# Scales of the second int8 matrix taken ahead of the last quotient, and bias additions held until z is rounded

### What does this kernel compute?

```python
x = x + _wkv(w, u, _layernorm(x), ctx_2048)            # stage A, time mixing
# stage B and the start of stage C: z = _layernorm(x)
def _quant_per_tensor(x):
    scale = jnp.maximum(jnp.max(jnp.abs(x)) / QMAX, EPS)
    return (jnp.clip(jnp.round(x / scale), -QMAX, QMAX).astype(jnp.int8), scale)
def _quant_per_channel(w):
    scale = jnp.maximum(jnp.max(jnp.abs(w), axis=1) / QMAX, EPS)
    return (jnp.clip(jnp.round(w / scale[:, None]), -QMAX, QMAX).astype(jnp.int8), scale)
def _dyn_quant_linear(x, w, b):
    qx, sx = _quant_per_tensor(x)
    qw, sw = _quant_per_channel(w)
    return jnp.matmul(qx, qw.T).astype(jnp.float32) * (sx * sw) + b     # the product is in int32
h = jax.nn.gelu(_dyn_quant_linear(z, w1, b1), approximate=False)       # w1 [1024, 256]
x = x + _dyn_quant_linear(h, w2, b2)                                    # w2 [256, 1024]
# then softmax attention over ctx_2048 and a ternary feed-forward part (stage C)
```

### What does the change do?

On VectorE, `w2_scales` moves from behind stage A into its step 8, ahead of `a_parts` and `a_mix` of the last pair. On GpSimd, the 16 additions of b2 wait until all four roundings of z (`qz_ready`) are done.

```diff
@@ GpSimd @@
             pool.wait_ge(b2_in, 16)
+            pool.wait_ge(qz_ready, 4)
             for n in range(SEQS):
                 b_bias(n)
@@ VectorE @@
             stage_a(dve, (1, a_num), (at_step(0), w1_scales), (3, a_max), (at_step(2), lambda: x_group(3)), (2, a_x2_stats),
-                    (at_step(1), lambda: x_group(2)), (0, a_entries), (0, a_den), (1, a_parts), (1, a_mix))
-            w2_scales()
+                    (at_step(1), lambda: x_group(2)), (0, a_entries), (0, a_den), (at_step(PAIRS), w2_scales), (1, a_parts), (1, a_mix))
```

### What does the profiler show before the change?

One profiled execution on the slowest core, in us unless ns is written; L12 is line 12 of the kernel. 1 busy time (PEld: TensorE's weight loads), 2 busy tenths in 40 slices (PEclk: granted clock), 3 DMA queues, 4 the chain that ended last, 5 costly groups with the idle time before them and its releaser, 6 DMA issues.

```text
span 282.1 us, 4725 instructions
## 1 busy us (share of the span) xinstructions
PE 207.3 (74%) x1370; PEld 164.9 (58%) x1370; DVE 212.0 (75%) x491; ACT 181.4 (64%) x364; POOL 135.7 (48%) x224
## 2 busy tenths in 40 slices
PE   0868878888630589825769799989898989896564
PEld 0657677777530455313557578776776868685442
DVE  4398958888745769974878687979899898866641
ACT  1456576777431859986166958596886866868523
POOL 3114645555529900002135394856849295748360
PEclk9979979999875599975599989999999999999996
DMA  5993101110000000000001101011020201110111
GB/s 166 327 378 99 40 0 41 37 38 2 0 0 0 0 1 2 0 8 29 0 0 41 37 0 40 1 37 37 0 74 0 74 0 41 37 37 3 38 37 37
DMA packets 11893, 12.28 MB, mean 44 GB/s; under 512 B 1122, under 2 KB 11364, under 8 KB 11876
## 3 DMA queue, kind: packets, MB, share of 16 engines
q1 hardware_dynamic: 11152, 11.54, 12.4%
q10 hardware_dynamic: 724, 0.53, 0.7%
HBM read 7.87 MB, written 2.10 MB: 35 GB/s over the span
## 4 chain that ended last, share of the span: by engine, by line
DVE 36%; PE 29%; ACT 12%; POOL 9%; issue 8%; DMA 3%; SPq 1%; DVEq 1%; POOLq 0%; ACTq 0%
DVE h_max L801 6%; ACT psum L572 4%; PE psum L997 4%; PE psum L1166 4%; PE psum L1125 4%; DVE entries L817 4%; DVE parts L729 3%; DMA hid<-in_L_ffn_w 3%; POOL x_all L398 3%; PE psum L1141 3%; PE psum L1117 2%; PE psum L1180 2%; ACT hid L561 2%; DVE parts L736 2%; PE psum L1096 2%
## 5 line engine op out<-in xcount | busy, mean ns | idle before, releaser
L997 PE MATMUL psum<-diag_bonus,entries 128*128 128x128 f32 x128 | 26.1, 309 | 11.1 <-POOL states L391 11.1
L427 POOL TENSOR_TENSOR x_all<-parts,x_all 128x256 f32 (+1 forms) x16 | 11.4, 724 | 42.8 <-DVE parts L823 42.7
L997 PEld LDWEIGHTS psum<-diag_bonus,entries 128*128 128x128 f32 x128 | 22.4, 219 | 12.9 <-ACT v_all L495 12.1
L572 ACT ACTIVATE psum<-psum,neg_max 128x256 f32<-128x256 f32 x32 | 14.3, 446 | 18.4 <-DVE neg_max L851 18.4
L398 POOL TENSOR_TENSOR x_all<-x_all,parts 128x512 f32<-128x512 f32 x8 | 15.3, 1912 | 19.3 <-DVE parts L736 19.3
L546 ACT ACTIVATE hid<-psum,vecs,s1x 128x1024 f32 x16 | 18.7, 1202 | 3.0 <-PE psum L1052 2.3
L1096 PE MATMUL psum<-w2T,entries 128*128 128x256 bf16 x128 | 17.7, 291 | 3.1 <-DVE entries L817 2.6
L561 ACT ACTIVATE hid<-hid,round_bias,scale_col 128x1024 f32<-128x1024 f32 (+1 forms) x16 | 19.1, 1263 | 0.9 <-DVE s2x_all L807 0.9
L998 PE MATMUL psum<-cst,states 128*128 128x128 f32 x64 | 19.2, 301 | 0.0
L1109 PE MATMUL psum<-kT_all,log_den 128*128 128x256 f32 (+1 forms) x64 | 17.4, 419 | 1.5 <-ACT log_den L566 1.5
L801 DVE TENSOR_REDUCE h_max<-hid 128x1 f32<-128x1024 f32 x16 | 18.2, 1208 | 0.0
(11 more groups left out here) (164 smaller groups left out, 653.1 us busy)
## 6 DMA issues: line engine op xcount, KB each, us to landing
ctx_all<-in_ctx SPq DMA_DIRECT2D x16, 128.0 KB, 2.1
hid<-in_L_ffn_w SPq DMA_DIRECT2D x2, 1024.0 KB, 9.5
ctx_all<-v_all SPq DMA_DIRECT2D x16, 128.0 KB, 2.0
out<-x_all SPq DMA_DIRECT2D x16, 128.0 KB, 1.7
x_all<-in_x SPq DMA_DIRECT2D x3, 512.0 KB, 10.9
x_all<-in_x SPq DMA_DIRECT2D x2, 256.0 KB, 4.6
raw_tern<-in_up_t SPq DMA_DIRECT2D x1, 512.0 KB, 9.6
raw_tern<-in_down_t SPq DMA_DIRECT2D x1, 512.0 KB, 10.3
```

Of the source, the lines that this page charges most:

```text
L572: last = nc.scalar.activation(attn_bank(s, DIM, c * DIM), attn_bank(s, DIM, c * DIM), ACT.Exp, bias=neg_max[s][:, c:c + 1], accum_out=row_ ...
L997: mm(out, entry[:, 1:SPAN], diag_bonus[:, c, :], start=True, stop=False)
```

### How fast was the old version?

| | |
|---|---|
| median of 3 runs | 285.15 us (282.54 to 286.23) |
| the profiled execution's own time | 284.22 us |
| its span | 282.1 us |
| mean granted TensorE clock | 0.906 |

### What was predicted before the run?

VectorE was taken to set the time around the change. The move's 4.3 us plus 0.45 us at the first rounding gave 4.75 us off 285.15 us, about 280.4 us, 80% range 278.5 to 282.6 us.

### Did it help?

New time over old: 0.9847, so faster.

| | before | after |
|---|---|---|
| median | 286.25 us (282.37 to 289.21, 14 runs) | 281.09 us (278.39 to 283.54, 14 runs) |
| profiled execution: own time, span | 284.22, 282.1 us | 279.54, 276.9 us |
| mean granted TensorE clock in it | 0.906 | 0.932 |

The ratio of after to before is 0.9847, 95% interval 0.9806 to 0.9888: 1.5% faster, 4.4 us of 286.25 (3.2 to 5.6). It leaves out executions over 1.5% above the fastest of their kernel, so it is not the quotient of the medians.

What follows compares the result with a forecast made beforehand.

Steps and rivals of the forecast that it cites:

- the first step of the forecast: VectorE, between last maximum of z and its scale: the whole 4.37 us of `w2_scales` stands on the path.
- At most 0.2 us more than the gap: VectorE ahead of the last pair's product L729: moved block takes 3.2 to 3.9 us, gap 3.71 us; gain 4.2 to 4.4 us.
- The first rounding: First rounding of z on VectorE, freed from GpSimd's additions: 0.70 us instead of 1.16 us, 0.45 us off the path.
- The way to the other side: Hidden layer: additions hold up each of 16 maxima and copies by about 0.5 us, costing 8 us; about 288.4 us.

### Why was the prediction right?

Forecast was 4.75 us off, 280.4 us, within 2%; measured was 281.09 us, by the ratio 0.9847 a gain of 4.4 us (3.2 to 5.6). The outcome and the main mechanism held. Sizes were off: the idle gap that the moved work was to fill, the length of that work, and the gain at the first rounding. Term by term the traces give 4.24 us up to the first rounding, by the move, 0.21 us from there on, by the freed rounding, and a loss of nothing or 0.74 us by the execution, together 4.45 or 3.71 us. That the forecast came so near the measured 4.4 us is in part luck, and the measured interval holds both sums.

- **The main cause: the row scales of w2 no longer stand between the last maximum of z and the scale of z.** This was the first step of the forecast, and it held. This block of VectorE instructions filled 4.37 us of that chain. With the move alone, the stretch from the last maximum of z to the first maximum of the hidden layer fell from 17.56 to 13.47 us, 4.09 of the 4.45 us of the whole change (13.11 us). That run's time, ratio 0.9897 (0.9832 to 0.9961), agrees but is too wide to size it.
- **"At most 0.2 us more than the gap" was the step that was mis-sized.** In its new place, ahead of the last pair's quotient, the block was to take 3.2 to 3.9 us, and VectorE's idle time there was put at 3.71 us. The block takes 2.95 us, with none of GpSimd's additions beside it. But the gap of 3.71 us was seen in an execution where TensorE, whose result the quotient needs, ran part of the last pair's 24 matmuls at 1.2 GHz (granted clock 0.61 from 76 to 80 us). With the same work at 2.4 GHz the gap is 2.13 us, and the last quotient is then held by 0.74 us; with the block put one step later the hold went and the way to the hidden layer's first maximum became 0.71 us shorter. In the two traces with both the slower stretch and the moved block, that of the move alone and that with ScalarE held, nothing was held: VectorE still idled 0.81 us between block and quotient. So the change is worth about 3.7 us in an execution without that slow stretch (4.45 - 0.74) and 4.45 us in one with it; I estimate this from the traces, no run paired them.
- **The first rounding.** The forecast gave the wait for the roundings 0.45 us on top of the move. Against the kernel before, the way from the start of the first rounding to the first maximum of the hidden layer became 0.21 us shorter: TensorE began 0.40 us sooner, and six of its first eight products then took 1.65 us at a granted clock of 0.87 instead of 1.46 us at 1.00. Against the move alone the whole stretch became 0.36 us shorter (13.47 to 13.11 us). Alone the wait gave 1.44 us, because the block in its old place shrank from 4.37 to 2.97 us as well. The two parts overlap (4.09 + 1.44 against 4.45 us), and the prediction rightly counted the stretched block only once.
- **The way to the other side** was that the additions would hold up 16 maxima and the copies out of PSUM by 0.5 us each. They ran beside the copies and the first maxima and changed neither: 1209 against 1208 ns for a maximum, 2.36 us for two copies both times. The prediction read this from the reduction that had run beside the additions without growing. The Trainium skill, SBUF — State Buffer, section "Who interferes with whom", says the same in general: a `tensor_scalar` in a two-port mode and a GpSimd instruction fully block each other, a `tensor_reduce` on this chip does not take the shared ports, nor does an instruction with at most one SBUF input outside those modes. The traces agree as far as times can: the scalings from SBUF to SBUF were longer beside the additions (128x2 0.72 against 0.17 us), the reduction (2.27 us) and the copies out of PSUM were not.
- **What the forecast did not weigh: ScalarE.** The block also releases 5.7 us of sums, roundings and a table load that stand ahead of ScalarE's first copy. After the change the load ended at 93.26 us and the copy began at 93.39: 0.13 us to spare. With ScalarE held until the scale of z was spread, VectorE was as early but the stretch grew to 15.90 us, and 2.79 of the 4.45 us were lost in its one trace: 1.7 us because the second copy came later, 1.1 us because TensorE, after idling for 1.94 us, ran its first eight products longer at 1.2 GHz (granted clock 0.54 over 11 us, 0.71 without the hold). How much of the 1.1 us another execution would lose is open. Nothing went wrong here, but it could have: had the block gone behind the scale instead of ahead, ScalarE would have been at least as late as in that run. That placement was not tried.

### What carries over to other kernels?

Work that only happens to stand between a reduction over everything and its use can cost its full length, as it did here, so look for idle time ahead of that reduction that ends on another engine, and check every reader of the moved result, not only the engine it stood on. Do not take the length of a gap from one execution: look at the granted clock of the engine that ends it, and prefer the gap that ends on something whose length doesn't change. Two cures for one stretch can overlap; run each alone before adding them. And follow a shorter instruction to the end of its stretch: of the 0.40 us won at the first rounding, 0.19 went back to TensorE's clock.

### What did the runs show of the hardware?

- A VectorE scaling from SBUF to SBUF was 0.4 to 0.6 us longer beside GpSimd's additions, whatever its own size: 128x2 took 0.72 us beside them and 0.17 without, two of 128x128 1.30 and 0.46, 128x8 0.69 and 0.23, two of 128x1024 2.29 and 1.42. One GpSimd addition took 0.72 us (median, before). Reductions, and scalings out of PSUM, did not change. GpSimd lost time too: its 16 additions took 12.78 us beside both pairs of roundings and one scaling of 128x8, and 11.02 us beside none.
- The granted clock of one stretch differs between executions of the same TensorE program. The last pair's 24 matmuls in stage A ran partly at 1.2 GHz in the kernel before, with the move alone and with ScalarE held (0.61, 0.56 and 0.52 in a stretch of it), and wholly at 2.4 GHz in the other three, though what TensorE did just before was the same: the same work over 8.47 us at a granted clock of 0.99 or 1.00, the last 2.60 us of it idle. It moved the end of that phase by 1.6 us (gaps of 3.71 and 2.13 us). The Trainium skill, TensorE: Matmul & The Clock Gate, Part 1, states that the point at which the clock changes varies from run to run, and these traces agree.
